# A flamingo gated stack on eight cores: regrouped loads, a new order of work on all engines, and fewer matmuls on zeros

**Profiler page.** How to read it: one execution, slowest core, us unless ns; L and a number is a source line. 1 busy time by engine, 2 the same in 40 slices (tenths; PEclk the granted TensorE clock), 3 DMA queues, 4 the chain that set the end, 5 groups by cost and what they waited for, 6 DMA issues and landing times.

```text
span 131.4 us, 3018 instructions; the slowest of 8 cores (129.6 to 131.4 us)
## 1 busy us (share of the span) xinstructions
PE 113.6 (87%) x1151; PEld 86.1 (66%) x1151; DVE 95.3 (73%) x300; ACT 56.1 (43%) x126; POOL 24.7 (19%) x35
## 2 busy tenths in 40 slices
PE   6769919979998998999996599999999999999930
PEld 4347705757565785678773367675877999899920
DVE  0245668667899979899887995966995786864372
ACT  4036236364348212444441583165585644355500
POOL 8210494421000042003322001700000020020011
PEclk9975685699999999999999999999999999999999
DMA  3999992000000000000000000000000000000001
GB/s 101 175 212 205 297 338 112 5 2 0 0 5 2 0 5 0 0 0 0 7 0 0 0 5 0 0 0 5 0 0 5 0 0 0 0 25 22 0 0 40
DMA packets 3405, 5.16 MB, mean 39 GB/s; under 512 B 1080, under 2 KB 2624, under 8 KB 3136
## 3 DMA queue, kind: packets, MB, share of 16 engines
q1 hardware_dynamic: 3104, 4.58, 13.1%
q10 hardware_dynamic: 288, 0.39, 1.2%
HBM read 4.71 MB, written 0.26 MB: 38 GB/s over the span
## 4 chain that ended last, share of the span: by engine, by line
issue 51%; DVE 17%; POOL 10%; PE 8%; DMA 8%; SPq 2%; ACT 1%; POOLq 0%; DVEq 0%
DMA rows<-in_rows 8%; PE ps L815 6%; POOL wraw L220 3%; POOL rstd L227 3%; DVE A L693 2%; DVE sm L699 2%; DVE xn L477 1%; DVE st L462 1%; PE ps L822 1%; POOL xr L244 1%; DVE mx L689 1%; DVE hh L607 1%; DVE xh L623 1%; POOL ln2g_s L238 1%; DVE mv L466 1%
## 5 line engine op out<-in xcount | busy, mean ns | idle before, releaser
L815 PE MATMUL ps<-zeros 128*128 128x256 bf16 x190 | 28.9, 293 | 1.9 <-POOL zeros L205 1.1
L815 PEld LDWEIGHTS ps<-zeros 128*128 128x128 bf16 x190 | 19.4, 104 | 6.2 <-issue 1.5
L227 POOL TENSOR_TENSOR rstd<-mv,mhalf 128x2 f32<-128x2 f32 x12 | 8.6, 715 | 66.7 <-DVE mv L469 66.7
L276 ACT ACTIVATE PT<-ps,col 128x256 f32<-128x256 f32 x32 | 13.4, 470 | 12.6 <-PE ps L815 12.4
L815 PE MATMUL ps<-xmT,w_s 128*128 128x256 f32 x64 | 16.5, 390 | 0.0
L815 PEld LDWEIGHTS ps<-w_s,PT 128*128 128x128 f32 x128 | 15.5, 192 | 0.9 <-ACT wT L276 0.4
L815 PE MATMUL ps<-w_s,PT 128*128 128x128 f32 x128 | 16.1, 276 | 0.0
L778 DVE SCALAR_TENSOR_TENSOR acc<-ps,wgt,acc 128x128 f32<-128x128 f32 x28 | 8.5, 345 | 6.7 <-PE ps L815 6.7
L815 PEld LDWEIGHTS ps<-xmT,w_s 128*128 128x128 f32 x64 | 11.2, 190 | 1.9 <-issue 0.4
L815 PE MATMUL ps<-hT,kT 32*64 32x128 f32 x128 | 6.4, 325 | 3.1 <-DVE rqc L579 3.1
L815 PEld LDWEIGHTS ps<-hT,kT 32*64 32x64 f32 x128 | 4.2, 158 | 4.8 <-DVE rqc L579 3.3
(11 more groups left out here) (188 smaller groups left out, 216.0 us busy)
## 6 DMA issues: line engine op xcount, KB each, us to landing
w_s<-in_w SPq DMA_DIRECT2D x2, 1024.0 KB, 10.8
wraw<-in_ffn SPq DMA_DIRECT2D x1, 560.0 KB, 8.3
rows<-in_rows SPq DMA_DIRECT2D x1, 454.0 KB, 10.6
wdir<-in_wdir SPq DMA_DIRECT2D x1, 448.0 KB, 10.3
w0T<-in_w ACTq DMA_DIRECT2D x1, 256.0 KB, 3.6
xin<-in_x SPq DMA_DIRECT2D x2, 128.0 KB, 5.1
out_dram<-res SPq DMA_DIRECT2D x4, 64.0 KB, 1.7
cT<-in_ctxT ACTq DMA_DIRECT2D x1, 128.0 KB, 4.2
```

Source lines behind the costliest of these rows:

```text
L227: pl.tensor_tensor(rstd[:, i - 1, g], mv[:, i - 1, g, :, 1], mhalf[:], ALU.pow)\
L276: act.activation(dst, source, f, **kw).then_inc(done["ScalarE"][g], 1)
L815: return pe.matmul(o, l, r, start=start, stop=stop)
```

**Starting point.**

| | us |
|---|---|
| median of 3 runs | 133.0 (132.88 to 133.26) |
| the profiled execution, span of the slowest core | 131.4 |
| spans of the eight cores | 129.6 to 131.4 |
| PE busy (of it, on zeros) | 113.6 (28.9) |
| DVE busy | 95.3 |
| ACT busy | 56.1 |
| POOL busy | 24.7 |

**Computes.**

```python
x = x + tanh(g_xattn[0]) * L0_xattn(layernorm(x), ctx, ctx, ...)     # 16 heads, normalized q and k, squared scores
x = x + tanh(g_ffn[0]) * L0_ffn(layernorm(x), ...)                   # fp4 blocks of 16 quantized, gate/up/down, I=352
x = x + tanh(g_xattn[1]) * L1_xattn(layernorm(x), ctx, ctx, mask, ...)   # one head, masked softmax
x = x + tanh(g_ffn[1]) * L1_ffn(layernorm(x), ...)                   # softmax attention of 16 heads, layernorm,
                                                                     # 8 experts with the top 2 of them, layernorm
```

**Patch.** Three things are changed. The biases by column, the two rows by parity and the four gates become one load, `small`, issued second; `ScalarE` now issues the second context load and the fp4 weights (`wraw`). All engines' lists are new (about the same steps in another order; only parts of them are shown). Of IDLE, twelve places with 63 matmuls are left, where there were 33 places with 190: the list that goes with the new order had 38 places, and the last 26 of them are taken out. After `f_xT.0:0` no zeros are multiplied any more.

```diff
 C_NAT, C_IND, C_HEAD, C_TRI, C_END = 128, 144, 160, 164, 228
 BQ0, BK0, BQ1, BK1, FBQ, FBK, B1 = 0, 1, 2, 3, 4, 5, 6
+N_COL = B1 + E * FCH
+S_PAR, S_GATE = N_COL, N_COL + 2 * S
+S_END = S_GATE + 4
 ROWS = ("bo0", "bv1", "fbo", "ln1_g", "ln1_b", "ln2_g", "ln2_b")
-R_GB, R_GATE = len(ROWS) * P, len(ROWS) * P + E
-R_END = R_GATE + 4
+R_GB = len(ROWS) * P
+R_END = R_GB + E
...
                 sp.dma_start(xin[:, 0], x_v[:, 0:T, :]).then_inc(ld_x[0], 16)
+                sp.dma_start(small[:], small_in).then_inc(ld_small, 16)
                 sp.dma_start(const[:], consts).then_inc(ld_const, 16)
                 for g in range(1, G):
-                    sp.dma_start(cT[:, g], ctxT[:, g * N:(g + 1) * N]).then_inc(ld_c[g], 16)
                     sp.dma_start(xin[:, g], x_v[:, g * T:(g + 1) * T, :]).then_inc(ld_x[g], 16)
-                sp.dma_start(col[:], cols).then_inc(ld_col, 16)
-                sp.dma_start(wraw[:], ffn).then_inc(ld_ffn, 16)
                 sp.dma_start(rows[:], wide(rows_in)).then_inc(ld_rows, 16)
-                sp.dma_start(par[:], parity).then_inc(ld_par, 16)
                 sp.dma_start(wdir[:], wdir_in).then_inc(ld_dir, 16)
                 sp.dma_start(msk[:].rearrange("p g t s -> p (g t) s"), m_v).then_inc(ld_m, 16)
...
                 act.dma_start(w0T[:], w0).then_inc(ld_w0, 16)
                 act.dma_start(cT[:, 0], ctxT[:, 0:N]).then_inc(ld_c[0], 16)
+                for g in range(1, G):
+                    act.dma_start(cT[:, g], ctxT[:, g * N:(g + 1) * N]).then_inc(ld_c[g], 16)
+                act.dma_start(wraw[:], ffn).then_inc(ld_ffn, 16)
...
                 def gates(g, k):
-                    act.wait_ge(ld_rows, 16)
-                    copy(g, tg[:], rows[:, R_GATE:R_END], ACT.Tanh)
+                    act.wait_ge(ld_small, 16)
+                    copy(g, tg[:], small[:, S_GATE:S_END], ACT.Tanh)
...
     "TensorE": """
-        a_k:0 a_k:1 a_xT:0 a_v:1 a_ssk:0 a_q:0 a_v:0 a_s.0:0 a_ssq:0 a_sh.0:0 a_s.1:0 a_sh.1:0 a_rqT:0 a_av.0:0
-        a_xT:1 a_av.1:0 a_q:1 a_o:0 a_ssq:1 w_t.0:2 w_t.1:2 w_t.2:2 a_ssk:1 f_xT.0:0 a_s.0:1 f_gu.0:0 f_xT.1:0
-        a_sh.0:1 f_gu.1:0 a_s.1:1 a_av.0:1 a_sh.1:1 a_rqT:1 c_k:0 a_av.1:1 c_v:0 f_hT.0:0 a_o:1 f_dn.0:0
...
+        a_k.0:0 a_xT.0:0 a_ssk.0:0 a_v.0:0 a_k.0:1 a_q.0:0 a_s.0:0 a_ssq.0:0 a_sh.0:0 a_s.1:0 a_sh.1:0
+        a_av.0:0 a_xT.0:1 a_rqT.0:0 a_q.0:1 a_av.1:0 a_o.0:0 a_ssq.0:1 a_v.0:1 w_t.0:2 w_t.1:2 w_t.2:2
+        a_ssk.0:1 f_xT.0:0 a_s.0:1 f_gu.0:0 f_xT.1:0 a_s.1:1 a_sh.0:1 f_gu.1:0 a_sh.1:1 a_av.0:1
+        a_rqT.0:1 a_av.1:1 a_o.0:1 f_hT.0:0 c_k.0:0 f_dn.0:0 f_hT.1:0 f_dn.1:0 f_xT.0:1 c_xT.0:0
...
     "VectorE": """
-        n1.0:0 n1.1:0 n1.2:0 x1:0 n1.0:1 n1.1:1 n1.2:1 a_rk.0:0 w_q.0:2 a_q.0:0 a_q.1:0 a_vb:0 w_q.1:2 w_q.2:2
-        w_q.3:2 a_rk.1:0 c_m.0:1 a_vz.0:0 c_m.0:0 c_m.1:0 a_rq.0:0 a_vz.1:0 a_rq.1:0 c_m.1:1 x1:1 a_vb:1 w_q.5:2
-        w_q.6:2 a_o:0 a_q.0:1 a_q.1:1 a_x:0 n2.0:0 a_rq.0:1 n2.1:0 n2.2:0 a_rq.1:1 x2.0:0 f_qx0.0:0 f_qx0.1:0
...
+        n1.0:0 n1.1:0 n1.2:0 x1.0:0 n1.0:1 n1.1:1 a_rk.0:0 n1.2:1 w_q.0:2 a_q.0:0 w_q.1:2 a_q.1:0
+        w_q.2:2 w_q.3:2 a_rk.1:0 x1.0:1 a_vb.0:0 a_rq.0:0 c_m.1:1 a_vz.0:0 a_vz.1:0 a_rq.1:0 c_m.0:1
+        w_q.5:2 w_q.6:2 a_o.0:0 a_x.0:0 n2.0:0 a_q.0:1 n2.1:0 n2.2:0 a_vb.0:1 a_rq.0:1 x2.0:0 f_qx0.0:0
+        x2.1:0 f_qx0.1:0 f_qx0.2:0 f_qx1.0:0 f_qx0.3:0 f_qx0.4:0 f_qx1.1:0 a_q.1:1 f_qx1.2:0 f_qx0.5:0
...
     "GpSimd": """
-        cleared.0:2 cleared.1:2 cleared.2:2 r1:0 r1:1 scaled.0:2 a_xb:0 w_q.0:2 a_xb:1 scaled.1:2 scaled.2:2
-        scaled.3:2 w_q.1:2 r2:0 r2:1 c_xb:0 r3:0 e_xb:0 r4:0 s_sb:0 c_xb:1 r3:1 e_xb:1 r4:1 r5:0 s_sb:1 r5:1
-        r6:0 r6:1""",
+        cleared.0:2 r1.0:0 r1.0:1 w_q.0:2 cleared.1:2 scaled.0:2 scaled.1:2 scaled.3:2 a_xb.0:0
+        scaled.2:2 w_q.1:2 r2.0:0 cleared.2:2 a_xb.0:1 r2.0:1 r3.0:0 c_xb.0:0 r4.0:0 c_xb.0:1 s_sb.0:0
+        r3.0:1 e_xb.0:0 e_xb.0:1 r4.0:1 r5.0:0 s_sb.0:1 r5.0:1 r6.0:0 r6.0:1""",
...
 IDLE = """
     a_k.0:0 17 0.0
-    a_s.0:0 8 0.1 VectorE.a_rk.0
-    a_sh.1:0 1 0.0 ScalarE.a_s.0
-    a_ssq.0:1 4 1.1
-    w_t.1:2 5 0.0 VectorE.a_o.0
-    w_t.2:2 5 0.0 VectorE.a_o.0
-    a_ssk.0:1 6 1.0 ScalarE.a_q.0
-    f_xT.0:0 5 0.0 VectorE.a_o.0
-    a_av.1:1 4 0.0 VectorE.f_u.1
-    f_dn.0:0 2 0.1 VectorE.f_u.1
-    f_hT.1:0 1 0.0 ScalarE.f_hT.0
-    f_dn.1:0 6 0.0 ScalarE.f_hT.0
-    f_xT.0:1 25 1.0 VectorE.a_o.0
-    c_xT.0:0 3 0.0 ScalarE.f_hT.0
-    c_s.0:0 5 0.1 VectorE.f_x.0
-    f_gu.1:1 4 1.3 ScalarE.a_s.1
-    c_pT.0:0 18 0.0 ScalarE.c_q.0
-    c_av.0:0 5 0.0 ScalarE.c_q.0
-    c_v.0:1 3 1.1 VectorE.f_u.1
-    s_xT.0:0 8 0.0 ScalarE.c_q.0
-    s_k.0:0 5 0.1 ScalarE.c_pT.0
-    f_dn.1:1 1 1.0 ScalarE.f_hT.0
-    c_q.0:1 5 1.1 VectorE.f_x.0
-    c_s.0:1 2 1.1 VectorE.f_x.0
-    s_t.0:0 5 0.0 VectorE.s_d.0
-    s_t.1:0 1 0.2 VectorE.s_d.1
-    s_av.1:0 3 0.1 ScalarE.s_t.0
-    c_av.0:1 3 1.0 ScalarE.c_q.0
-    s_o.0:0 2 0.1 ScalarE.s_rT.0
-    s_xT.0:1 19 1.0 ScalarE.c_q.0
-    s_k.0:1 5 1.1 ScalarE.c_pT.0
-    e_xT.0:1 2 1.0 VectorE.s_o.0
-    e_y.7:1 2 1.0 ScalarE.e_h.13
+    a_xT.0:0 6 0.0
+    a_s.0:0 9 0.2
+    a_s.1:0 2 1.0
+    a_rqT.0:0 2 0.1
+    a_av.1:0 1 1.1
+    a_o.0:0 4 0.2
+    w_t.0:2 1 1.1
+    w_t.1:2 5 0.0
+    w_t.2:2 5 0.0
+    a_ssk.0:1 6 0.0
+    f_xT.0:0 5 0.0
 """
...
-        "cols": np.stack([a[L0 + "Wq_b"], a[L0 + "Wk_b"], a[X1 + "bq"], a[X1 + "bk"], a[F1 + "bq"], a[F1 + "bk"], *b1],
-                         axis=1),
+        "small": np.concatenate([
+            np.stack([a[L0 + "Wq_b"], a[L0 + "Wk_b"], a[X1 + "bq"], a[X1 + "bk"], a[F1 + "bq"], a[F1 + "bk"], *b1], axis=1),
+            np.repeat(np.stack(by_parity, axis=1), S, axis=0).reshape(P, 2 * S),
+            np.tile(np.concatenate([a["g_xattn"], a["g_ffn"]]), (P, 1))], axis=1),
         "rows": np.concatenate([a[L0 + "Wo_b"], a[X1 + "bv"], a[F1 + "bo"], a[F1 + "ln1_g"], a[F1 + "ln1_b"],
-                                a[F1 + "ln2_g"], a[F1 + "ln2_b"], a[F1 + "gb"], a["g_xattn"], a["g_ffn"]]),
-        "parity": np.repeat(np.stack(by_parity, axis=1), S, axis=0),
+                                a[F1 + "ln2_g"], a[F1 + "ln2_b"], a[F1 + "gb"]]),
...
```

More of the change, by code:

```diff
@@ L73, in places, with flamingo_gated_stack @@
     return found
-def flamingo_gated_stack(nc, x, ctxT, mask, consts, w0, cols, rows_in, parity, ffn, wdir_in, gw, b2, w1, w2, out):
+def flamingo_gated_stack(nc, x, ctxT, mask, consts, w0, small_in, rows_in, ffn, wdir_in, gw, b2, w1, w2, out):
     x_v, m_v, o_v = (ap.rearrange("(t p) d -> p t d", p=P) for ap in (x, mask, out))
@@ L93, in flamingo_gated_stack @@
         tri = const[:, C_TRI:C_END].rearrange("p (a b) -> p a b", a=E)
-        w0T = sb("w0T", [4, P]); col = sb("col", [B1 + E * FCH]); rows = sb("rows", [R_END]); par = sb("par", [2, S])
+        w0T = sb("w0T", [4, P]); small = sb("small", [S_END]); rows = sb("rows", [R_END])
+        col = small[:, 0:N_COL]
+        par = small[:, S_PAR:S_GATE].rearrange("p (a s) -> p a s", a=2)
         wraw = sb("wraw", [WW]); WB = WW // BLK
@@ L157, in flamingo_gated_stack @@
         ld_c = [signal("ld_ctx%d" % g) for g in range(G)]; ld_x = [signal("ld_x%d" % g) for g in range(G)]
-        ld_const = signal("ld_const"); ld_w0 = signal("ld_w0"); ld_col = signal("ld_col"); ld_rows = signal("ld_rows")
-        ld_par = signal("ld_par"); ld_ffn = signal("ld_ffn"); ld_m = signal("ld_mask"); ld_dir = signal("ld_dir")
+        ld_const = signal("ld_const"); ld_w0 = signal("ld_w0"); ld_small = signal("ld_small"); ld_rows = signal("ld_rows")
+        ld_ffn = signal("ld_ffn"); ld_m = signal("ld_mask"); ld_dir = signal("ld_dir")
         ld_gate = signal("ld_gate"); ld_b2 = signal("ld_b2"); ld_w1 = signal("ld_w1"); ld_w2 = signal("ld_w2")
@@ L293, in a_k @@
                         after(act, "TensorE", "a_k", g)
-                        act.wait_ge(ld_col, 16)
+                        act.wait_ge(ld_small, 16)
                         copy(g, kT0[:, g], bank(g, 2), ACT.Identity, bias=col[:, BK0:BK0 + 1])
@@ L546, in a_vb @@
                     after(ve, "TensorE", "a_v", g)
-                    ve.wait_ge(ld_par, 16)
+                    ve.wait_ge(ld_small, 16)
                     end(g, ve.tensor_tensor(vb[:, g], bank(g, 3).rearrange("p (b n) -> p b n", n=S),
@@ L1176 @@
     "TensorE": """
-        a_k:0 a_k:1 a_xT:0 a_v:1 a_ssk:0 a_q:0 a_v:0 a_s.0:0 a_ssq:0 a_sh.0:0 a_s.1:0 a_sh.1:0 a_rqT:0 a_av.0:0
-        a_xT:1 a_av.1:0 a_q:1 a_o:0 a_ssq:1 w_t.0:2 w_t.1:2 w_t.2:2 a_ssk:1 f_xT.0:0 a_s.0:1 f_gu.0:0 f_xT.1:0
-        a_sh.0:1 f_gu.1:0 a_s.1:1 a_av.0:1 a_sh.1:1 a_rqT:1 c_k:0 a_av.1:1 c_v:0 f_hT.0:0 a_o:1 f_dn.0:0
-        f_hT.1:0 f_dn.1:0 f_xT.0:1 c_xT:0 f_gu.0:1 c_q:0 c_s:0 f_xT.1:1 f_gu.1:1 c_pT:0 c_av:0 c_k:1 f_hT.0:1
-        c_v:1 f_dn.0:1 s_xT:0 s_k:0 s_q:0 f_hT.1:1 s_v:0 f_dn.1:1 s_s.0:0 s_s.1:0 s_sh.0:0 s_sh.1:0 c_xT:1 c_q:1
@@ L1182 @@
[L1182 to L1186, removed]
@@ L1187 @@
```

(55 more changed lines are left out.)

**Forecast.** Bounds: loads and fp4 weights to about 30 us, VectorE from 45 to 85, TensorE from 85 to 125. Sum: 133.0 - 3 - 1 + 6 + 1 = 136.0 us, rounded down to 135.5, range 130 to 140.5.

**After the run.** The edit cost 6.6% of the run time.

| | before | after |
|---|---|---|
| time, median | 133.0 us (132.88 to 133.33) | 142.34 us (141.30 to 143.57) |
| profiled execution: span of the slowest core | 131.4 us | 140.2 us (its own time: 142.34) |
| spans of the eight cores | 129.6 to 131.4 | 135.4 to 140.2 |

The kernel is 9.3 us slower: the ratio is 1.0662, with a 95% interval of 1.0609 to 1.0716.

The account below looks back on a forecast made before the run.

Parts of the forecast that it names:

- the zeros held TensorE's clock: 45 to 85 us: without the zeros, TensorE's clock goes down and comes back several times, half of this stretch at 1.2 GHz.
- the loss of the zeros: From 45 us on: clock falls cost 6 us behind VectorE and about 1 us more where TensorE bounds.
- the rounding down: Whole kernel: 136.0 us rounded down to 135.5, as the zeros themselves also held up some real matmuls.
- the gain of start and order: Start: biases and gates come earlier in the small load, 3 us gained; new order behind it, 1 us.
- the price of a fall of the clock at the entry of the stretch that TensorE bounds: Entry of 85 to 125 us, where TensorE is busy 39.9 of 40 us: one fall costs about 1 us more.
- The middle, from 45 to 85 us: VectorE sets the pace; half at the lower clock adds 9 us of TensorE time, two thirds, 6 us, showing.
- The rival named in the forecast: 45 to 85 us: longer matmuls hide behind VectorE's work, 1 to 2 us show, 130.5 us; chance of faster 0.30.

**Why the prediction was right in its direction and wrong in its size.**

The change took out the matmuls on zeros in the later two thirds of the kernel, regrouped the loads and changed the order of work; it took 142.34 us in place of 133.0. The forecast was 135.5 us, at most 140.5.

**Main cause: the zeros held TensorE's clock, and without them it fell.** This was forecast as the mechanism, and the runs show it. "Late" are the 139 matmuls on zeros behind the point from which the changed kernel multiplies none (`f_xT.0:0`). With the old loads and the old order kept and only these taken out, the kernel took 142.6 us against 133.24, 9.4 us more. With the new loads and order kept and the late zeros put back, it took 133.28 us, 9.1 us less than the changed kernel. With the same places and instructions but 16 columns in place of 256 it took 142.85 us, so neither the waits nor the count of instructions did it. TensorE's f32 matmuls of 128x256 took 687 ns on average between 60 and 85 us, and 414 ns before, each on the slowest core. The Trainium skill, "TensorE: Matmul & The Clock Gate", section "What's actually happening", puts it this way: "the default state is throttled, and activity releases the throttle"; the trace agrees, with a granted clock of 0.52 right behind a stretch of 2 us in which TensorE was busy for 0.40, and of 1.00 where 12 more matmuls on zeros filled that gap. Yet a gap alone doesn't settle it: behind the same gap the clock fell on five of eight cores and stayed at 1.00 on three.

**Where the forecast's 6.8 us of error lie.** The sum had 129.0 us for the new loads and order with the clock held (133.0 - 3 - 1); with the late zeros back they took 133.28 us, 4.3 us more. It had 7 us (6 + 1) for the loss of the zeros; taking them out of that kernel cost 9.1 us, 2.1 us more. The last 0.5 us is the rounding down, for zeros that hold up real matmuls, which no run shows. So the two steps that failed are the gain of start and order, the larger miss, and the price of a fall of the clock at the entry of the stretch that TensorE bounds.

**The step that failed most: the gain of start and order.** It was 4 us in the sum, and nothing that can be measured came of it: with the late zeros back, the ratio to the kernel before was 0.998 (0.9936 to 1.0024). What follows is measured between marks, the mean starts over eight cores of GpSimd's power for a layer norm, named by the norm's number and the group of tokens. The start got shorter on average by 2.2 us up to the second norm of group 1 (45.0 to 42.8 us), not by 3. The forecast had read its waits from the profile's slowest core, whose last pass over the fp4 weights starts at 24.87 us; on another core of the same execution it starts at 22.58, and the mean went from 23.5 to 22.2 us. That this pass waits behind the chain from the biases and gates is shown by no row: its own row names VectorE's work on the same weights. Then 1.6 us of the 2.2 went again up to the third norm of group 0, for two reasons. In the new order TensorE waits 1.7 us for VectorE from about 40 us on, and the clock falls behind that gap on some cores: with twelve more matmuls on zeros there, the stretch was 0.8 us shorter and the kernel took 132.55 us against 132.93 of the kernel before. The other 0.8 us belong to the new order itself: the stretch took 3.6 us on every core before, and takes 4.3 us where the clock holds. Loads and order weren't tried apart, so what each is worth stays open.

**The price of a fall at the entry of the stretch that TensorE bounds was put too low.** One fall there was priced at about 1 us. It cost 2.8 us between the fifth norms of the two groups in the changed kernel, 3.5 us against the same order with its zeros back, and 4.4 us in the old order (22.0 against 26.4 us). One place of 19 matmuls on zeros just ahead of this stretch brought it all back, and took the kernel from 142.34 to 138.94 us. The gap that makes the clock fall lies ahead of the stretch, at about 80 to 85 us, and holds little real work; the bill comes behind it, where TensorE is busy without a pause and every matmul at the lower level pushes the end. The forecast had seen that TensorE was busy for 39.9 of 40 us there, and took the price of a fall from no row.

**The middle, from 45 to 85 us, came out near the forecast, in part by luck.** The forecast said that half of it would run at 1.2 GHz. The granted clock there, averaged over the eight cores, was 0.74, which is 52% of the time at 0.5 and the rest at 1.0 ((1 - 0.74) / 0.5). But no row had given the half, and on single cores the share went from 34% to 82% (0.83 to 0.59). From the third to the fifth norm of group 0, about 48 to 85 us, the change cost 4.4 us (34.4 us before, 38.8 after), where 6 us had been put down; that is half, not two thirds, of the 9 us of longer matmuls that the forecast had.

**What the sum had no term for: the slowest of eight cores.** The average core of the changed kernel lost less than the kernel did. In the executions whose spans are on record the mean span went from 130.1 to 137.7 us, the slowest core's from 131.1 to 140.2. The difference between the two grew from 1.0 to 2.5 us, as the falls of the clock don't come at the same places on each core. The same page of the Trainium skill says in that section that the window over which TensorE's activity is watched runs free of the kernel's start, which would make the cores differ. That the cores differ is what the trace shows (mean clocks of 0.80 to 0.875 for the same instructions); that the window is the reason no run here tested.

**The rival named in the forecast**, that the longer matmuls hide behind VectorE's other work (130.5 us), is out: VectorE's own busy time from 45 to 85 us sank from 34.75 to 28.80 us on the slowest cores, so it waited for them.

By the marks, up to the mean start of the last norm: 0.6 us won up to the third norm of group 0, 4.4 us lost up to the fifth norm of group 0, 2.8 us up to the fifth norm of group 1, and 0.2 us from there: 6.8 us. Of the rest up to 9.3 us, 1.5 us lie in the slowest core's distance from the mean, and most of what is left in the profiled execution of the kernel before, whose mean span was 0.6 us longer than usual (130.7 against 130.1 us).

**What to carry to other kernels.**

Matmuls on zeros aren't idle decoration where TensorE has gaps: look at the granted clock behind each gap, and price a fall by what TensorE has to do behind it, not by what stands in the gap. Few of them in the right place do most of the work: 19 matmuls ahead of the stretch that TensorE bounds were worth 3.4 of 9.3 us, three places with 62 about 6 us. A new order of work can move the gaps, so places for zeros have to be found anew for it, and the clock has to be read on all cores, as the slowest one sets the time.

**What the runs showed of the hardware.**

- TensorE's total busy time says nothing of its clock: it was 113.6 us in the kernel before, 114.0 us in the changed one with 127 matmuls fewer, 114.6 us with late matmuls on zeros of 16 columns and 115.5 us with those of 256 (each on its slowest core), while the times were 133.0, 142.34, 142.85 and 133.28 us. PEclk has to be read itself.
- Matmuls on zeros of 16 columns, 139 of them at the places where those of 256 columns held the clock, didn't hold it.
- Cores with the same instructions differed by up to 4.8 us in one execution (135.4 to 140.2 us) once gaps were left open; with the gaps filled it was 1.8 us before. In the old order without late zeros one core had a mean clock of 0.925 and a span of 135.7 us, while the others had 0.820 to 0.855 and 138.4 to 140.3 us.
